# Values as the stationary side of the weighted sum: attention outputs written already transposed

## The edit

The weighted sum now has the values as the stationary operand (128 keys by 128 columns of the head) and 64 columns of the transposed probabilities as the moving one, so that its result is the output transposed. The step X and the buffer `o_norm` are gone. The normalisation moves from the outputs, on ACT, to the probabilities ahead of their transpose, on POOL; T waits for it. ACT and DVE split the result of O directly. The orders on the engines are rewritten to match.

```diff
-PE_STEP = [("S", 0), ("Q", 0), ("Q", 1), ("V", 0), ("Q", 2), ("T", 0), ("T", 1), ("G", 0),
-           ("Q", 3), ("O", 0), ("O", 1), ("S", 1), ("V", 1), ("P", 0), ("Q", 4), ("X", 0),
-           ("X", 1), ("G", 1), ("Q", 5), ("T", 2), ("W", 0), ("W", 1), ("V", 2), ("T", 3),
-           ("Q", 6), ("O", 2), ("O", 3), ("G", 2), ("Q", 7), ("X", 2), ("X", 3), ("V", 3),
-           ("W", 2), ("W", 3)]
+PE_STEP = [("S", 0), ("Q", 0), ("Q", 1), ("V", 0), ("Q", 2), ("G", 0), ("T", 0), ("Q", 3),
+           ("T", 1), ("V", 1), ("O", 0), ("O", 1), ("S", 1), ("P", 0), ("Q", 4), ("G", 1),
+           ("Q", 5), ("W", 0), ("W", 1), ("V", 2), ("T", 2), ("Q", 6), ("G", 2), ("T", 3),
+           ("O", 2), ("Q", 7), ("O", 3), ("V", 3), ("W", 2), ("W", 3)]
...
+POOL_STEP = [("N", 0), ("QB", 1), ("N", 1), ("GL", 0), ("QB", 3), ("PG", 0), ("PL", 0),
+             ("GL", 1), ("N", 2), ("QB", 5), ("N", 3), ("GL", 2), ("QB", 7), ("GT", 0)]
...
+POOL_LAST = [("N", 0), ("N", 1), ("N", 2), ("N", 3)]
...
+                    if kind == "N":
+                        at_n = probs[:, n % 2].rearrange("p (b k) -> p b k", b=4)
+                        pool.wait_ge(summed, p * 4 + n + 1)
+                        pool.tensor_tensor(
+                            out=at_n, in0=at_n,
+                            in1=row_inv[:, n % 2].rearrange("p (b o) -> p b o", o=1)
+                            .broadcast_to([128, 4, 128]), op=ALU.mult).then_inc(p_normed, 1)
...
                     if kind == "O":
                         act.wait_ge(o_ready, unit + 1)
-                        act.wait_ge(summed, unit + 1)
-                        result = UNIT_BANK[n]
-                        for b in range(4):
-                            last = act.activation(o_norm[:, n % 2, b * 128:b * 128 + 128],
-                                                  result[:, b * 128:b * 128 + 128], ACT.Identity,
-                                                  scale=row_inv[:, n % 2, b:b + 1])
-                        last.then_inc(o_kept, 1)
-                    if kind == "X":
-                        act.wait_ge(o_turned, unit + 1)
                         act.activation(o_hi[:, n % 2], UNIT_BANK[n][:, :], ACT.Copy) \
                             .then_inc(oh_kept, 1)
...
                     if kind == "T":
-                        pe.wait_ge(exped, unit + 1)
+                        pe.wait_ge(p_normed, unit + 1)
...
                         pe.wait_ge(p_kept, unit + 1)
-                        result = UNIT_BANK[n]
+                        if n % 2 == 0:
+
+                            pe.wait_ge(w_ready, unit + 1)
                         for b in range(4):
                             for c, source in enumerate((v_off, v_sb)):
                                 q0 = b * 128 + 64 * c
                                 last = pe.matmul(
-                                    result[64 * c:64 * c + 64, b * 128:b * 128 + 128],
-                                    probs_t[:, n % 2, q0:q0 + 64],
+                                    UNIT_BANK[n][:, q0:q0 + 64],
                                     source[:, slot, group * 4 + b, head * 128:head * 128 + 128],
-                                    start=True, stop=True)
+                                    probs_t[:, n % 2, q0:q0 + 64], start=True, stop=True)
                         last.then_inc(o_ready, 1)
-                    if kind == "X":
-                        pe.wait_ge(o_kept, unit + 3)
-                        if n % 2 == 0:
-
-                            pe.wait_ge(w_ready, unit + 1)
-                        for b in range(4):
-                            last = pe.transpose(UNIT_BANK[n][:, b * 128:b * 128 + 128],
-                                                o_norm[:, n % 2, b * 128:b * 128 + 128],
-                                                id_sb[:, :])
-                        last.then_inc(o_turned, 1)
```

More of the change, by code:

```diff
@@ L47 @@
[L47 to L55, removed]
@@ L56 @@
-DVE_LAST = [("M", 0), ("M", 1), ("N", 0), ("M", 2), ("N", 1), ("M", 3), ("XL", 0), ("XL", 1),
-            ("W", 0), ("N", 2), ("W", 1), ("N", 3), ("XL", 2), ("XL", 3), ("ZV", 0), ("W", 2),
+PE_STEP = [("S", 0), ("Q", 0), ("Q", 1), ("V", 0), ("Q", 2), ("G", 0), ("T", 0), ("Q", 3),
[3 rows of a table added]
+ACT_STEP = [("E", 0), ("E", 1), ("V", 0), ("T", 0), ("GH", 0), ("T", 1), ("V", 1), ("O", 0),
+            ("O", 1), ("E", 2), ("E", 3), ("PH", 0), ("GH", 1), ("V", 2), ("T", 2), ("GH", 2),
+            ("T", 3), ("O", 2), ("O", 3), ("V", 3), ("GR", 0)]
@@ new lines @@
+DVE_STEP = [("M", 0), ("M", 1), ("QA", 0), ("N", 0), ("QA", 1), ("N", 1), ("QA", 2), ("G", 0),
[3 rows of a table added]
+POOL_STEP = [("N", 0), ("QB", 1), ("N", 1), ("GL", 0), ("QB", 3), ("PG", 0), ("PL", 0),
+             ("GL", 1), ("N", 2), ("QB", 5), ("N", 3), ("GL", 2), ("QB", 7), ("GT", 0)]
+PE_LAST = [("S", 0), ("S", 1), ("T", 0), ("T", 1), ("O", 0), ("O", 1), ("T", 2), ("T", 3),
+           ("W", 0), ("W", 1), ("O", 2), ("O", 3), ("W", 2), ("W", 3), ("Z", 0), ("Z", 1)]
+ACT_LAST = [("E", 0), ("E", 1), ("T", 0), ("E", 2), ("T", 1), ("O", 0), ("O", 1), ("E", 3),
+            ("T", 2), ("T", 3), ("O", 2), ("O", 3), ("ZR", 0), ("U", 0), ("ZH", 0), ("ZH", 1),
+            ("U", 1)]
@@ L58 @@
+DVE_LAST = [("M", 0), ("M", 1), ("N", 0), ("M", 2), ("N", 1), ("M", 3), ("OL", 0), ("OL", 1),
+            ("N", 2), ("N", 3), ("W", 0), ("W", 1), ("OL", 2), ("OL", 3), ("ZV", 0), ("W", 2),
             ("W", 3), ("ZN", 0), ("ZL", 0), ("ZL", 1)]
+POOL_LAST = [("N", 0), ("N", 1), ("N", 2), ("N", 3)]
 FILL_KINDS = "QVGP"
@@ L112, in build @@
         probs_t = sb("probs_t", [128, 2, 512])
-        o_norm = sb("o_norm", [128, 2, 512])
         o_hi = sb("o_hi", [128, 2, 512], f32r)
@@ L198, in build @@
         p_turned, p_kept, summed = sem("p_turned"), sem("p_kept"), sem("summed")
-        o_ready, o_kept, o_turned = sem("o_ready"), sem("o_kept"), sem("o_turned")
+        p_normed, o_ready = sem("p_normed"), sem("o_ready")
         oh_kept, ol_kept, w_ready, w_added = (
@@ L453, in step @@
                         lo_of_wo(p + 2, 1 - slot)
-            steps(pool, POOL_STEP, [], step)
+            steps(pool, POOL_STEP, POOL_LAST, step)
             pool.wait_ge(scored, 4 * PAIRS - 3)
@@ L494, in _ @@
                 act.sem_inc(kept, 1)
-            act.sem_inc(o_kept, 2)
             def split_lora_hi(n, used):
@@ L903, in step @@
                         dve.wait_ge(exped, unit + 1)
-                        dve.wait_ge(o_kept, unit + 1)
                         dve.reciprocal(row_inv[:, n % 2], row_sum[:, n % 2]).then_inc(summed, 1)
-                    if kind == "XL":
+                    if kind == "OL":
                         dve.wait_ge(oh_kept, unit + 1)
```

## What the kernel has to compute

```python
scores = einsum('bhqd,bhkd->bhqk', Q, K) / sqrt(DH)
attn = softmax(scores + mask, axis=-1)      # mask: j <= i and j >= i - 63
out = einsum('bhqk,bhkd->bhqd', attn, V)
out = out.transpose(0, 2, 1, 3).reshape(b, l, H * DH)
out = _lora_proj(out, wo, oA, oB, lora_scale)
return residual + out
```

## Baseline

| what | value |
|---|---|
| time, median of 3 | 489.42 us (487.27 to 489.68) |
| profiled execution, its own time | 486.66 us |
| its span | 484.9 us |
| PE busy | 439.1 us, 91% of the span |
| PEld busy | 385.1 us, 79% |
| DVE busy | 294.7 us, 61% |
| ACT busy | 253.6 us, 52% |
| POOL busy | 229.3 us, 47% |
| chain that ended last, by engine | PE 78%, DVE 11%, ACT 5%, issue 2%, DMA 2% |

### Profiler output for the unedited kernel

The page is one execution under the profiler, slowest core; times in us unless marked ns, Lnnn a source line. Parts: engine busy times, 40 slices in busy tenths (PEclk is TensorE's granted clock), DMA queues, the critical chain, the costliest instruction groups (busy, mean ns, idle before and its releaser), DMA issues.

```text
span 484.9 us, 10309 instructions
## 1 busy us (share of the span) xinstructions
PE 439.1 (91%) x3809; PEld 385.1 (79%) x3809; DVE 294.7 (61%) x520; ACT 253.6 (52%) x696; POOL 229.3 (47%) x176
## 2 busy tenths in 40 slices
PE   1689599999999999999999999777698999999994
PEld 0468489889888889888888888766587888888884
DVE  4997957567566566666665665524557444554453
ACT  3641556466566466566466455364575545445441
POOL 2326895555555555555554553201244555645641
PEclk9859799999999999999999999978799999999999
DMA  8910510430420510510600300700021432333311
GB/s 240 355 42 1 142 62 1 99 106 1 115 85 0 130 70 0 138 62 0 161 39 0 82 1 2 207 29 5 23 75 52 140 105 85 113 99 96 109 55 43
DMA packets 17161, 38.45 MB, mean 79 GB/s; under 512 B 2353, under 2 KB 8625, under 8 KB 16625
## 3 DMA queue, kind: packets, MB, share of 16 engines
q1 hardware_dynamic: 16880, 37.73, 26.7%
q10 hardware_dynamic: 256, 0.39, 0.3%
HBM read 29.21 MB, written 1.05 MB: 62 GB/s over the span
## 4 chain that ended last, share of the span: by engine, by line
PE 78%; DVE 11%; ACT 5%; issue 2%; DMA 2%; SPq 0%; POOL 0%; DVEq 0%; ACTq 0%; POOLq 0%
PE bank L1050 52%; PE bank L1293 7%; PE bank L1209 6%; PE bank L1184 6%; PE bank L1195 3%; DMA lora_raw<-in_lora_pairs 2%; DVE o_lo L908 2%; PE bank L1221 2%; ACT probs L620 1%; PE bank L1068 1%; PE bank L1278 1%; DVE w_lo L256 1%; DVE rot_b L781 1%; DVE rot_a L783 1%; DVE q_t L813 1%
## 5 line engine op out<-in xcount | busy, mean ns | idle before, releaser
L1050 PE MATMUL bank<-hi_t,w_hi 128*128 128x512 f32 x240 | 98.6, 411 | 8.8 <-DVE w_lo L256 5.7
L1050 PE MATMUL bank<-lo_t,w_hi 128*128 128x512 f32 x240 | 96.2, 401 | 0.0
L1050 PE MATMUL bank<-hi_t,w_lo 128*128 128x512 f32 x240 | 95.2, 397 | 0.0
L462 POOL TENSOR_TENSOR w_lo<-w_raw,w_hi 128x640 fp32r<-128x640 f32 x28 | 44.2, 1580 | 72.6 <-ACT w_hi L599 72.4
L620 ACT ACTIVATE probs<-probs,neg_max 128x128 f32<-128x128 f32 x128 | 49.6, 391 | 38.3 <-DVE neg_max L899 38.3
L1050 PEld LDWEIGHTS bank<-hi_t,w_hi 128*128 128x128 f32 x240 | 46.6, 194 | 18.2 <-issue 10.6
L1050 PEld LDWEIGHTS bank<-hi_t,w_lo 128*128 128x128 f32 x240 | 46.4, 193 | 10.6
L1050 PEld LDWEIGHTS bank<-lo_t,w_hi 128*128 128x128 f32 x240 | 46.7, 194 | 6.7
L550 ACT ACTIVATE v_sb<-bank 128x512 f32<-128x512 f32 x32 | 19.0, 593 | 56.9 <-PE bank L1050 56.9
L634 ACT ACTIVATE o_norm<-bank,row_inv 128x128 f32<-128x128 f32 x128 | 34.8, 381 | 24.8 <-PE bank L1209 24.8
L399 POOL TENSOR_TENSOR q_t<-rot_a 128x512 f32<-128x512 f32 x16 | 20.6, 1287 | 50.5 <-DVE rot_a L783 49.5
(11 more groups left out here) (152 smaller groups left out, 1198.7 us busy)
## 6 DMA issues: line engine op xcount, KB each, us to landing
w_raw<-in_w_up SPq DMA_DIRECT2D x28, 320.0 KB, 3.0
w_raw<-in_w_qkv SPq DMA_DIRECT2D x8, 768.0 KB, 6.0
v_off<-v_sb SPq DMA_DIRECT2D x8, 512.0 KB, 5.9
v_off<-v_sb SPq DMA_DIRECT2D x8, 448.0 KB, 4.0
wo_raw<-in_w_down SPq DMA_DIRECT2D x28, 128.0 KB, 2.1
lora_raw<-in_lora_pairs SPq DMA_DIRECT2D x9, 384.0 KB, 4.5
wo_raw<-in_w_o SPq DMA_DIRECT2D x8, 256.0 KB, 5.9
x_sb<-in_x SPq DMA_DIRECT2D x1, 1024.0 KB, 6.5
```

The costliest lines, as they stand in the source:

```text
L462: pool.tensor_tensor(out=w_lo[:, s % 2, 0, 0:UPW], in0=raw_up(s), in1=w_hi[:, s % 2, 0, 0:UPW].bitcast(f32), op=ALU.subtract) \
L1050: last = pe.matmul(dst, lhs(a, at), rhs(b, at), start=n == 1, stop=n == 3 * len(contraction), **more)
```

## Timing with the edit

The edit cost 10.9% of the run time.

The changed kernel took 540.85 us in the median, the kernel before 488.35 us (one execution more than in the table of the kernel before). The ratio is 1.1088, with a 95% interval of 1.1045 to 1.1131, so the change costs 52.5 us, or 11%.

What follows compares the result with a forecast made beforehand. The prediction took PE to bound the loop: O's 0.85 us more less X's 0.44 us a unit made about 12.5 us over 32 units, and the last pair gave back 4 us. 489.4 + 12.5 - 4 = 498 us, range 491 to 506.

Steps and rivals of the forecast that it cites:

- what POOL takes on costs and gains little: Loop over pairs: PE is the limit, ACT and POOL busy about half, so POOL's added work costs and gains little.
- a microsecond or two: Loop: the waits and the new orders may add or save this much.
- O would grow from 0.95 to about 1.8 us a unit: O on PE: eight full-width matmuls run one after the other, loads don't shrink; 0.85 us more a unit.
- the way to a faster end that the prediction gave (471 us): O's loads hidden, O near 0.9 us a unit; X's 14 us and last pair's 4 us saved; faster: chance 0.13.
- dropping X gives 0.44 us a unit: PE's stream: removing X saves 0.44 us a unit, from 0.88 us for two units.
- the last pair would give back some 4 us: Last pair: ACT's scalings (1.0 and 1.9 us) and X leave, a POOL multiplication enters; ends some 4 us earlier.
- Its sum, 498 us,: Whole kernel: 489.4 + 12.5 - 4 = 498 us; slower by over 0.5%: chance 0.80.

## Afterwards

### Why the prediction was wrong

The main cause of the measured outcome is that TensorE's transposes of the probabilities wait for the new normalisation on GpSimd, which stands in that engine's order list behind work that isn't urgent. PE stood 36.7 us ahead of these transposes. With the multiplication left out the kernel took 497.76 us in place of 540.85; with it kept, complete, but put on VectorE behind the reciprocal, 499.87 us; and with it kept on GpSimd and merely moved up in the order list, 508.84 us. So 43 us of the 52.5 us belong to the normalisation on GpSimd, and 32 us of them to its order alone. (Two series are compared here; the kernel before took 488.35 us in one and 486.77 us in the other.) The other 11 us stay with the better order too: 4.9 us of them are in the last pair, where GpSimd has only the multiplications to do and TensorE nothing to fill in, so that the multiplication and its hand-overs lie on the chain.

In the points below PE is TensorE and POOL is GpSimd; T is the transposes of the probabilities, O the product with the values, X the transposes of the outputs, which the change drops. A unit is one head for half of the tokens; 28 units are in the loop over seven pairs of heads and 4 in the last pair.

Point by point:

- **The prediction said that what POOL takes on costs and gains little, as it was busy only half of the loop.** This is the step that failed. POOL is still only 56% busy in the loop. But the change put one of its operations between the exponential and a transpose that PE's list reaches at a fixed place, and the busy share did not tell when POOL's list reaches that operation. At 169.26 us a reciprocal was ready; POOL did 1.31 and 1.28 us of weight splitting first and began the multiplication at 172.47; PE, whose list has the transposes next, stood 1.78 us. The waits in the loop add to 28.5 us, those in the last pair to 8.2 us. The prediction allowed "a microsecond or two" for the waits in the loop and the new orders. It did not walk through POOL's list, where the second multiplication stands behind a rotation of 2.5 us and the third behind two splits of about 1.3 us each; so its sum had nothing for this wait.
- **It said that O would grow from 0.95 to about 1.8 us a unit, since the pairs of half-width matmuls fall apart and full-width fp32 loads don't shrink.** Right, to within 0.07 us a unit. The changed kernel's chain has 16 records, one unit, in 1.73 us. With only the operands of O exchanged the loop took 280.0 us in place of 257.7, and 28 units at 0.78 us make 21.8 of these 22.3 us. The whole kernel took 512.51 us, against 486.77 us before. Were PE's time set by the 64 moving columns, as in the way to a faster end that the prediction gave (471 us), neither would have grown. The Trainium skill, "TensorE: Matmul & The Clock Gate", section "LDWEIGHTS (loading the stationary operand)", puts a load at columns / 1.2 ns, whatever the rows; for 128 columns that gives an estimate of 107 ns, and the trace agrees, with 16 records in 1.73 us, or 108 ns each. The Trainium skill, "TensorEngine Tiling (Array Packing)", section "When to Use Tiling", advises, where the moving side has 64 columns, to swap the operands and tile by columns, which is the form of the kernel before; the trace agrees, with 0.95 us a unit in that form and 1.73 us in the other.
- **It said that dropping X gives 0.44 us a unit.** About right. The loop with O exchanged and X kept took 280.0 us, the loop without X, without the scaling and with the new lists 264.0 us: 16 us over 28 units, 0.57 us a unit for all three together. PE's busy time fell by 14.0 us of it (272.28 to 258.29 us), 0.50 us a unit; how much of that is X and how much the lists, these runs don't separate. The prediction's product is a little small: its 0.85 less 0.44 us is 0.41 us a unit, and over 32 units 13.1 us, not 12.5.
- **It said that the last pair would give back some 4 us.** It did not. Even with no normalisation at all it took 34.0 us against 32.6. The granted clock was 0.75 in that stage against 0.84. In the run without the multiplication two units of O took 6.73 us, where the clock was 0.50, against 3.46 us at full clock. An estimate from these numbers: O lost 3.3 us there to the clock, most of what was to come back. In the changed kernel the last pair took 38.5 us, with 8.2 us of waits for POOL. The stage behind it took 3.7 us more than before at a clock of 0.94 against 0.98. It took 148.4 us, 3.8 us more than before, with the multiplication left out, with it moved up in POOL's list, and with only the operands of O exchanged; with the multiplication on VectorE 146.8 us, 2.2 us more. Why the clock stays low longer there is not settled.
- **Its sum, 498 us,** is what the kernel takes when nothing waits for the normalisation (497.76 us measured). That agreement is partly luck. Measured were 6.3 us more in the loop, 1.4 us in the last pair and 3.8 us behind it; the prediction had 12.5 us from O and X, 4 us back in the last pair and nothing behind it.

The waits also cost beyond themselves. Against the run with no multiplication, the loop is 39.1 us longer (303.1 against 264.0 us), with 28.6 us more idle time of PE (34.3 against 5.7) and 10.6 us more busy time for the same matmuls. Part of that is the clock, 0.97 in the loop against 0.99: read in stretches of 4 us, it was under 1.00 near 96, 222 and 260 us as well, where the run with no multiplication has 1.00 from 63 us on. Stretch length times what the clock lacks to 1.00 adds to 8.6 us against 3.4 us, so about 5 us of the 10.6 are the clock, by that estimate; the rest is open. The timeline of PE in the changed kernel, behind two such waits:

```profile
215.00 0.66 PE L1188 MATMUL bank<-id_sb,probs 128*128 128x128 f32 x4 [1.79 <-POOL probs L441]
...
216.41 0.39 PE L1043 MATMUL bank<-lo_t,w_hi 128*128 128x512 f32 x1
216.64 0.40 PE L1043 MATMUL bank<-hi_t,w_lo 128*128 128x512 f32 x1
...
218.47 0.66 PE L1188 MATMUL bank<-id_sb,probs 128*128 128x128 f32 x4 [1.20 <-POOL probs L441]
...
221.18 0.63 PE L1043 MATMUL bank<-lo_t,w_hi 128*128 128x512 f32 x1
221.60 0.63 PE L1043 MATMUL bank<-hi_t,w_lo 128*128 128x512 f32 x1
```

The stretch behind the second wait (us, PE busy, PEclk, DMA share, GB/s):

```profile
218.40:225.00 6.60, 6.53 (x38) 0.74 0.00 0
```

The same matmul starts every 0.23 us before the second wait and every 0.42 us from 221.18 us on; the granted clock was 1.00 from 205 to 218.4 us and 0.74 from 218.4 to 225 us. The 0.42 us stretches are at 1.2 GHz, the others at 2.4 GHz. There were 21 such waits in the loop, and the clock fell behind only some of them; with the multiplications moved up in POOL's list, and 7 waits left, it fell behind none.

### What to carry to other kernels

When a change puts a step on another engine, the engine's busy share prices its load, not the wait. Read that engine's order list up to the step, add what stands ahead of it, and compare with when the reader's list reaches it. Over leaving it out, the same multiplication cost 2 us on the engine that made its input, 11 us on a half-idle one with a better order, and 43 us there with the order as written.

Swapping matmul operands to save a transpose pays only if the loads allow it: here the eight matmuls of a unit took 0.95 us with half-width loads in pairs and 1.73 us with full-width fp32 loads, 108 ns a load with only 64 columns moving behind it. So the swap cost 0.78 us a unit to save about half a microsecond.

### What the runs showed of the hardware

The multiplication of 128x512 fp32 took 1.03 to 1.05 us on GpSimd in the changed kernel. On VectorE its times were of two kinds (least, median and greatest ns):

```profile
L894 DVE TENSOR_TENSOR probs<-probs,row_inv x32: 691/693/1798, 62.0 to 334.7; 128x512 f32<-128x512 f32 x32
```

19 of the 32 took 0.69 us, the other 13 from 1.23 to 1.80 us, and each of these 13 started while an instruction was running on GpSimd and ran beside GpSimd's instructions for most of its time. One of them:

```profile
176.04 1.29 POOL L396 TENSOR_TENSOR q_t<-rot_a 128x512 f32<-128x512 f32 x1 [6.90 <-DVE rot_a L770]
176.08 1.80 DVE L894 TENSOR_TENSOR probs<-probs,row_inv 128x512 f32<-128x512 f32 x1
```

The multiplication before it, at 174.07 us with GpSimd idle, took 0.69 us. GpSimd's next instruction, begun at 177.28 us beside the long one, took 1.74 us, where it takes 1.28 us in the changed kernel. With the multiplication on VectorE, GpSimd was busy 148.15 us in the loop, against 141.64 us for the same operations where it was left out. The Trainium skill, "GPSIMD Engine Reference", section "1. Specifications", says that GpSimd shares its SBUF interfaces with VectorE, with contention where a VectorE instruction has two SBUF inputs. The trace agrees: this VectorE instruction has two SBUF inputs, and it is longer where it starts beside a running GpSimd instruction, and so is the GpSimd instruction that starts beside it. It cost little here, as neither engine set the time of the loop: the kernel took 2 us more than with the multiplication left out.
